# Low parts of the expert input weights written tile by tile by VectorE

## The edit

VectorE's low parts of W1 and W0 in the first MoE are written in another order: for each half k, the 128 columns of tile m side by side. The operation reads the chunk in its natural order; its output pattern has three free dimensions, with 128 elements between neighbours of the innermost. `up` takes the low weights of tile m from the new place; its high weights are read as before. The chunks that GpSimd does, and those of the other stages, are as before.

```diff
+    def low_tile(self, i, k, m):
+        return self.lows[:, i % self.SLOTS, k * HID0 + m * P:k * HID0 + (m + 1) * P]
+
     def low(self, eng, i):
         self.landed(eng, i)
+        if self.gathers(i) and (i - self.FFN0) % 3 != 2:
+            natural = lambda t: t.rearrange("p (k j m) -> p k j m", k=KD, m=HID0 // P)
+            eng.tensor_tensor(self.lows[:, i % self.SLOTS, :].rearrange("p (k m j) -> p k j m", k=KD, m=HID0 // P),
+                              natural(self.raw[:, i % self.SLOTS, :]), natural(self.tops(i)), ALU.subtract).then_inc(self.s_lowv, 1)
+            return
         pieces = 1 if self.on_vector(i) else self.PIECES
...
+    def in_weights(self, r, chunk, wp, k, m):
+        return self.stream.low_tile(chunk, k, m) if wp == 1 else self.stream.part(chunk, 0, KD)[:, k, m:HID0:self.TILES]
+
     def up(self, pe, n):
...
-                        mm = pe.matmul(self.S.ps[:, bank, i * cap:(i + 1) * cap], self.stream.part(chunk, wp, KD)[:, k, m:HID0:self.TILES],
+                        mm = pe.matmul(self.S.ps[:, bank, i * cap:(i + 1) * cap], self.in_weights(r, chunk, wp, k, m),
```

More of the change, by code:

```diff
@@ L1084, in up @@
                     pe.wait_ge(self.s_lo, n - 1)
-            for j, (wp, ap) in enumerate(PASSES):
+            passes = PASSES
+            for j, (wp, ap) in enumerate(passes):
                 if n == self.first[r]:
@@ L1093, in up @@
                         at = (2 * ap + k) * cap
-                        mm = pe.matmul(self.S.ps[:, bank, i * cap:(i + 1) * cap], self.stream.part(chunk, wp, KD)[:, k, m:HID0:self.TILES],
+                        mm = pe.matmul(self.S.ps[:, bank, i * cap:(i + 1) * cap], self.in_weights(r, chunk, wp, k, m),
                                        self.ztr[:, r % 2, at:at + cap], start=(i == 0 and j == 0 and k == 0),
-                                       stop=(j == 2 and k == KD - 1), skip_group_check=True)
+                                       stop=(j == len(passes) - 1 and k == KD - 1), skip_group_check=True)
                         if (n, which, j, i, k) == (0, 0, 0, 0, 0):
```

## The program it belongs to

```python
x = x + tanh(g_xattn[0]) * depool(layernorm(x), ctx, ...)        # stage 1
x = x + tanh(g_ffn[0]) * moe(layernorm(x), Wg, bg, W0, b0, W1, b1, W2, b2)
x = x + tanh(g_xattn[1]) * cross_attention(layernorm(x), ctx, ...)
x = x + tanh(g_ffn[1]) * latent_attention_and_moe(layernorm(x), ...)

def moe(x, Wg, bg, W0, b0, W1, b1, W2, b2):                      # 256 -> 1024 -> 256
    gate_logits = x @ Wg + bg
    top_vals, top_idx = top_k(gate_logits, 2)
    w = softmax(top_vals)
    combine = sum(one_hot(top_idx, 8) * w[..., None], axis=-2)
    h = einsum('td,edh->eth', xf, W0) + b0[:, None, :]
    g = silu(einsum('td,edh->eth', xf, W1) + b1[:, None, :])
    y = einsum('eth,ehd->etd', h * g, W2) + b2[:, None, :]
    out = einsum('te,etd->td', combine, y)
```

## Where the time went without the edit

| | before |
|---|---|
| median of 3 runs | 308.21 us (306.42 to 308.48) |
| the profiled execution, its own time | 308.04 us |
| its span, slowest core (all cores) | 306.0 us (298.2 to 306.0) |
| PE busy, share of the span | 264.0 us, 86% |
| PE weight loads busy | 211.3 us, 69% |
| VectorE busy | 195.7 us, 64% |
| GpSimd busy | 156.7 us, 51% |
| ScalarE busy | 116.9 us, 38% |
| L1094 (`up`) in the chain that ended last | 17% |
| L1116 (`down`) in that chain | 11% |
| L217 on VectorE (low parts) in that chain | 2% |

### Its profile

How to read it: one execution, slowest core, us unless ns; L and a number is a source line. 1 busy time by engine, 2 the same in 40 slices (tenths; PEclk the granted TensorE clock), 3 DMA queues, 4 the chain that set the end, 5 groups by cost and what they waited for, 6 DMA issues and landing times.

```text
span 306.0 us, 6510 instructions; the slowest of 8 cores (298.2 to 306.0 us)
## 1 busy us (share of the span) xinstructions
PE 264.0 (86%) x2717; PEld 211.3 (69%) x2717; DVE 195.7 (64%) x384; ACT 116.9 (38%) x268; POOL 156.7 (51%) x171
## 2 busy tenths in 40 slices
PE   3898689597995999999989969889969479999992
PEld 2676544386894886789989937676737357888882
DVE  4598780869589266567998444886665872744442
ACT  2715030234252152344443344193133465653550
POOL 3364397199389363437997960133999940000000
PEclk9958959889798799999999999999989756999999
DMA  6993196096183066369868799900040000000001
GB/s 165 315 270 80 40 306 206 4 346 201 39 255 120 0 235 182 148 222 317 268 232 313 238 277 272 311 28 1 2 137 2 0 2 2 0 2 0 2 0 35
DMA packets 15122, 42.64 MB, mean 139 GB/s; under 512 B 1838, under 2 KB 8934, under 8 KB 11510
## 3 DMA queue, kind: packets, MB, share of 16 engines
q0 software_dynamic: 3456, 25.17, 25.2%
q1 hardware_dynamic: 11340, 16.93, 18.6%
q10 hardware_dynamic: 298, 0.14, 0.2%
HBM read 41.97 MB, written 0.26 MB: 138 GB/s over the span
## 4 chain that ended last, share of the span: by engine, by line
PE 69%; DVE 19%; issue 5%; ACT 5%; POOL 1%; DVEq 0%; POOLq 0%
PE banks L1094 17%; PE banks L1116 11%; PE banks L1246 7%; PE banks L1260 7%; PE banks L558 3%; PE banks L546 2%; DVE g_ws_lows L217 2%; PE banks L1814 2%; PE banks L1149 2%; PE banks L1530 2%; PE banks L1437 2%; PE banks L144 2%; DVE g_la_mx L1936 2%; DVE g_n_z L617 1%; DVE g_xa_pt L1618 1%
## 5 line engine op out<-in xcount | busy, mean ns | idle before, releaser
L217 POOL TENSOR_TENSOR g_ws_lows<-g_ws_raw 128x512 bf16<-128x512 f32 x80 | 87.1, 1123 | 11.2 <-DMA g_ws_raw<-in_L_xattn_Wkv 8.9
L195 POOL DMA_INDIRECT g_ws_raw<-in_L_ffn_W,g_ws_idx x24 | 33.1, 1378 | 48.9 <-PE banks L1094 27.5
L1094 PE MATMUL banks<-e_ztr,g_ws_raw 128*128 128x256 bf16 (+6 forms) x512 | 48.9, 248 | 3.3 <-DVE g_kv_v L580 3.3
L217 DVE TENSOR_TENSOR g_ws_lows<-g_ws_raw 128x2048 bf16<-128x2048 f32 x18 | 51.3, 2853 | 0.0
L1094 PEld LDWEIGHTS banks<-e_ztr,g_ws_raw 128*128 128x128 bf16 x512 | 43.4, 157 | 5.6 <-issue 3.7
L1185 DVE SCALAR_TENSOR_TENSOR banks<-banks,g_eb_col,g_e_acted 128x256 f32<-128x256 f32 (+6 forms) x64 | 19.6, 365 | 29.1 <-PE banks L1094 29.1
L1160 ACT ACTIVATE g_e_acted<-banks,g_eb_col 128x256 f32<-128x256 f32 (+6 forms) x64 | 19.7, 380 | 47.4 <-PE banks L1094 47.4
L1116 PE MATMUL banks<-g_ws_raw,g_e_hg 128*128 128x256 bf16 (+5 forms) x176 | 27.5, 284 | 3.7 <-DVE g_e_hg L1191 2.4
L1094 PE MATMUL banks<-e_ztr,g_ws_lows 128*128 128x256 bf16 (+6 forms) x256 | 27.3, 244 | 0.0
L1284 DVE TENSOR_TENSOR g_e_hg<-banks,g_e_hg 128x512 bf16<-128x512 f32 x16 | 11.1, 691 | 21.6 <-ACT g_e_hg L1279 21.6
L1116 PEld LDWEIGHTS banks<-g_ws_raw,g_e_hg 128*128 128x128 bf16 (+5 forms) x176 | 17.7, 106 | 10.0 <-DVE g_e_hg L1191 2.7
(11 more groups left out here) (334 smaller groups left out, 482.6 us busy)
## 6 DMA issues: line engine op xcount, KB each, us to landing
g_ws_raw<-in_L_ffn_w SPq DMA_DIRECT2D x16, 512.0 KB, 9.1
g_ws_raw<-in_L_xattn_Wkv SPq DMA_DIRECT2D x4, 1024.0 KB, 13.2
g_ws_raw<-in_L_xattn_Wq SPq DMA_DIRECT2D x1, 1024.0 KB, 7.5
g_ws_raw<-in_L_xattn_Wout SPq DMA_DIRECT2D x1, 1024.0 KB, 9.8
dp_ctx<-in_ctx SPq DMA_DIRECT2D x1, 512.0 KB, 5.4
g_ws_raw<-in_L_ffn_W,g_ws_idx POOLq DMA_INDIRECT x24, 8.7
g_sh_x<-in_x SPq DMA_DIRECT2D x1, 256.0 KB, 2.8
dp_win<-in_L_xattn_W_in SPq DMA_DIRECT2D x1, 256.0 KB, 6.2
```

The lines of the kernel that those rows point to most:

```text
L195: pool.indirect_dma_start(out=self.raw[:, i % self.SLOTS, :], out_offset=None, in_=self.tables[which], in_offset=bass.IndirectOffsetOnAxis ...
L217: eng.tensor_tensor(self.lows[:, i % self.SLOTS, cols], self.raw[:, i % self.SLOTS, cols], self.tops(i)[:, cols], ALU.subtract).then_inc(s ...
L1094: mm = pe.matmul(self.S.ps[:, bank, i * cap:(i + 1) * cap], self.stream.part(chunk, wp, KD)[:, k, m:HID0:self.TILES], self.ztr[:, r % 2, a ...
```

## Forecast, written ahead of the run

The prediction took PE's chain of waits in the first MoE as the bound: of 3.3 us saved by quicker loads, 1.0 + 1.2 = 2.2 us would arrive, giving 306.0 us, range 303.5 to 310.0.

## On the chip

Change in run time: +33.1%.

| | before | after |
|---|---|---|
| median | 307.39 us (306.42 to 308.48, 4 runs) | 410.41 us (406.97 to 415.12, 4 runs) |
| the profiled execution, its own time | 308.04 us | 408.16 us |
| its span, slowest core | 306.0 us | 406.3 us |
| VectorE busy | 195.7 us, 64% | 311.3 us, 77% |
| GpSimd busy | 156.7 us, 51% | 261.5 us, 64% |

The ratio is 1.331, 95% interval 1.317 to 1.345: a third slower, where 306.0 us was forecast.

A forecast was written before the change was run, and what follows sets the result against it.

The forecast's parts named there:

- the scattered writes: VectorE's 2-byte writes in the changed operation, 2048 elements at 1.1 ns or more each, expected to fit in its pace.
- the rival: First MoE: writes cost VectorE 2 us more per operation, 16 operations, adding 10 to 16 us, about 320 us; slower, chance 0.17.
- almost as tied up as PE: VectorE busy 14.16 of 15 us while experts with 86 and 102 columns run, so PE can't get far ahead.
- The gain side: Contiguous low weight loads in `up` of the first MoE save PE 3.3 us, 2.2 us of it arriving.
- that half: About half of the saving of all experts but the last, 1.2 us, was kept; the last expert's 1.0 us whole.

## Afterwards

### Why the prediction was wrong

**The main cause.** The kernel became 103 us slower (307.39 to 410.41 us, ratio 1.331) because VectorE's 16 operations that write the low parts took 10.2 us each instead of 2.9, 116 us more in all, most of it in a stage of 118 us in which VectorE had been idle for only 37. VectorE does its queue in order, and TensorE waited behind these operations for the low parts of weights and hidden values; the stage took 218 us. They took so long because single bf16 elements were written 256 bytes apart. With each run of 8 elements written side by side, in the same number of runs and the same input order (and the weights loaded with a stride again), the operation took 2.28 us and the kernel 1.0036 times the time of before. With the contiguous operations of the kernel before done four times over, so that VectorE was as busy as in the changed kernel but wrote nothing scattered, the kernel took 410.76 us.

**The step that failed: the scattered writes were put at no cost.** The prediction says of VectorE's operation: "so I expect the scattered 2-byte writes to fit in its pace". It was argued from how fast TensorE loads scattered columns, 128 in 61 ns, which is 0.5 ns each. That is a read by another engine, and no row joined it to VectorE's writes. (Nor is the 1.1 ns per element that it was compared with in the row that it names: the mean of 2853 ns there is 1.4 ns per element, and 1.1 is the undisturbed 2.28 us.) Measured, a single scattered bf16 element costs VectorE 4.6 ns, where a contiguous one takes 1.1. None of the rows that the prediction used showed a VectorE operation with single elements written apart, so the price was unknown; it should have stood as unknown and widened the range up to the rival's time at least, not been borrowed.

**The rival was named, and mis-sized twice.** The prediction's other side was that the writes do cost VectorE, 2 us more for each of the 16 operations, and that VectorE then sets the pace from the fourth expert on: about 320 us. That mechanism is what happened. But the cost is 7.3 us for each in the mean, and TensorE waited for VectorE from the first expert on. Its step from VectorE's time to the kernel's was too small as well: 32 us were to add 10 to 16. Measured, 28 us more on VectorE (contiguous writes, reads 32 bytes apart) cost 19, 66 us (a different pattern for each expert) cost 55, and 116 us cost 103. So some 9 to 13 us of the added work were hidden, not 37. In parts of the stage there was next to nothing to hide it in: where the experts with 86 and 102 columns run, the prediction called VectorE "almost as tied up as PE", and its own row has VectorE the busier one, 14.16 us of 15 against 13.73.

**The gain side was right in its mechanism.** With VectorE as before and only the weight loads made contiguous, the load fell from 155 to 100 ns. Low products whose weight loads are contiguous were forecast to go at the larger of 30 ns and their columns; at 64 columns they save 32 ns each (31 forecast), and TensorE's busy time on them fell by 3.1 us over the experts with up to 170 columns (3.3 forecast). Of this the kernel gains 1.3 us (ratio 0.9958, interval 0.9913 to 1.0003), where 2.2 were forecast by keeping half of what the larger experts save. The interval holds the 2.2 and also nothing, so that half is neither shown nor refuted. Even without its cost the change would have been worth less than 1%.

**Where the boundaries lie.** The Trainium skill's page "SBUF — State Buffer" (section "Door 1: The DMA port swizzle") has SBUF in lines of 16 bytes, with full bandwidth only for two or more accesses to a line in a row. VectorE's reads agree with that rule: with 8 bytes between f32 neighbours the operation took 2.28 us, with 16 bytes 4.04. So do TensorE's weight loads, 100 ns at 4 bytes between columns (the high weights of the last mixture) and 155 at 16. The writes fit lines of 16 bytes (2048 single elements took 9.32 us at a step of 16 bytes and 9.41 at 256; 508 elements in pairs took 0.68 us within a line and 2.45 us across two), but not the rule of two accesses: single bf16 writes 8 bytes apart, two to a line, already took 4.8 us instead of 2.3. The measurement decides.

### What to carry to other kernels

Before an output pattern is turned, look at the step between neighbouring elements and not at the length of the runs: here single bf16 elements 16 bytes or more apart took VectorE 4.1 times as long as contiguous ones, at 8 bytes 2.1 times, and at 4 bytes or in aligned contiguous runs next to nothing more. If a layout has to be turned, strided reads (1.7 times) were cheaper here than strided writes, but both cost more than the quicker weight loads gave back. And compare the gain with what the engine that pays can hide: some 3 us of TensorE time were bought with 116 us of VectorE time, of which only 9 to 13 us could be hidden, though VectorE had been idle for 37 us of the stage.

### What the runs showed of the hardware that was not expected

- VectorE, `tensor_tensor` of 2048 elements for each partition, f32 and bf16 in, bf16 out, quickest ones: contiguous 2.28 us; neighbours written 4, 8, 16, 32 and 256 bytes apart 2.42, 4.81, 9.32, 9.69 and 9.41 us. Both operations at 32 bytes started while GpSimd was at work, so its 0.3 us more mean little.
- Aligned contiguous pairs, quads and eights of bf16, 256 bytes apart: 2.28, 2.37 and 2.63 us (the last started while GpSimd was at work, and eights 32 bytes apart took 2.28). What fits all of these rows is that writes of half a 4-byte word cost about 4.6 ns for each visit to a 16-byte line, and writes of both halves do not. That was put together afterwards and is not shown; f32 outputs, which would test it, were not tried.
- One such operation held a conversion on GpSimd for its whole length, 9.18 us instead of 0.62. The Trainium skill's page "SBUF — State Buffer" (section "SBUF: two separate sides") describes a port pair that the two engines lock for a whole instruction when VectorE has two SBUF inputs and GpSimd reads SBUF too; the trace agrees. In the other direction an operation of 2.28 us took 4.95 us beside GpSimd's work.
